# Decoder layer on one core: the head transposes move within a step of the linear-attention stage

### Which function is being tuned?

```python
q = feature_map((x @ Wq).reshape(B, S, H, D), proj)      # elu(. @ proj) + 1
k = feature_map((x @ Wk).reshape(B, S, H, D), proj)
v = (x @ Wv).reshape(B, S, H, D)
def step(carry, qkv):
    kv, ksum = carry
    kv = kv + kt[..., :, None] * vt[..., None, :]
    ksum = ksum + kt
    num = einsum('bhd,bhde->bhe', qt, kv)
    den = einsum('bhd,bhd->bh', qt, ksum) + EPS
    return (kv, ksum), num / den[..., None]
...
return out @ Wo                                           # heads joined
```

### What does the change do?

In a step of the first stage the four transposes of the normalised heads, which stood between the value products and the key projection, are issued first, ahead of the query projection, directly behind the tiles of the step before. A wait of the first group that guards their bank moves with them.

```diff
@@ -503,13 +503,15 @@
                             hi, lo = (xt_hi, xt_lo) if P_XT < p < NP - 2 else (xtn_hi, xtn_lo)
                             if p == P_XT + 1:
                                 pe.wait_ge(cur_ready, 2 * g + 2)
+                            if first and p == 2:
+
+                                pe.wait_ge(t_cp, len(T_JOBS) + 1)
+                            if not (first and p < 2):
+                                ot_transposes((p - 2) % NP, u - 2, first and p == 2)
                             if two:
                                 q_step((p + 2) % NP, u + 2, hi, lo)
                             if first and p < 2:
                                 m_product(2 + p)
-                            if first and p == 2:
-
-                                pe.wait_ge(t_cp, len(T_JOBS) + 1)
                             if first and p == 3:
                                 pe.wait_ge(p_lo, len(dests))
                                 pe.wait_ge(s_lo, 2)
@@ -521,8 +523,6 @@
                                 v_half(p, 1, xtn_hi, xtn_lo, use(g, first, last, f"v{p}"))
                             elif not last:
                                 v_half(p - GB, 0, xtn_hi, xtn_lo, use(g, first, last, f"v{p}"))
-                            if not (first and p < 2):
-                                ot_transposes((p - 2) % NP, u - 2, first and p == 2)
                             if two:
                                 k_step((p + 2) % NP, u + 2, hi, lo)
                             if p == P_XT and not last:
```

### What does the profiler show before the change?

The page is one execution under the profiler, slowest core; times in us unless marked ns, Lnnn a source line. Parts: engine busy times, 40 slices in busy tenths (PEclk is TensorE's granted clock), DMA queues, the critical chain, the costliest instruction groups (busy, mean ns, idle before and its releaser), DMA issues. The chain is left out here.

```text
span 1356.7 us, 50872 instructions
## 1 busy us (share of the span) xinstructions
PE 1308.9 (96%) x19853; PEld 1106.4 (82%) x19853; DVE 1046.3 (77%) x2486; ACT 981.4 (72%) x2066; POOL 464.1 (34%) x464
## 2 busy tenths in 40 slices
PE   8999999999999999999869999999999999999995
PEld 7788888888888888888658888888888888888884
DVE  5887777787777787777757878888887887888763
ACT  6877777777877777877547777777777767777762
POOL 2222222222222222222324354443435444444421
PEclk9999999999999999999989999999999999999997
DMA  9300000000000000000000000000000000000000
GB/s 239 90 3 1 0 0 0 0 0 0 0 0 0 0 0 0 0 0 0 2 4 8 7 13 14 13 13 11 7 13 13 14 13 13 8 11 13 13 16 16
DMA packets 43909, 19.24 MB, mean 14 GB/s; under 512 B 21915, under 2 KB 42331, under 8 KB 43867
## 3 DMA queue, kind: packets, MB, share of 16 engines
q1 hardware_dynamic: 43707, 18.61, 5.8%
q10 hardware_dynamic: 160, 0.03, 0.0%
HBM read 11.01 MB, written 4.19 MB: 11 GB/s over the span
## 5 line engine op out<-in xcount | busy, mean ns | idle before, releaser
L731 POOL TENSOR_TENSOR a_fq<-a_e_q,a_r_q 128x512 f32<-128x512 f32 x128 | 164.9, 1288 | 463.1 <-ACT a_e_q L607 463.1
L1025 POOL TENSOR_TENSOR b_pm<-b_e,b_rsum 128x1024 f32<-128x1024 f32 x64 | 122.5, 1914 | 363.0 <-DVE b_rsum L1461 363.0
L769 DVE TENSOR_TENSOR a_am<-PS,causal 128x512 f32<-128x512 f32 x256 | 164.4, 684 | 27.5 <-PE PS L423 27.5
L604 ACT ACTIVATE a_r_q<-PS 128x512 f32<-128x512 f32 x128 | 76.6, 599 | 144.9 <-PE PS L351 144.9
L787 DVE TENSOR_TENSOR a_ot_lo<-PS,a_ot_hi 128x512 fp32r<-128x512 f32 x128 | 88.5, 691 | 91.2 <-ACT a_ot_hi L626 91.1
L431 PEld LDWEIGHTS PS<-a_v,a_am 64*64 64x64 f32 x6144 | 118.9, 134 | 47.8 <-issue 47.8
L431 PE MATMUL PS<-a_v,a_am 64*64 64x65 f32 x6144 | 142.8, 222 | 6.3 <-DVE a_on L782 2.9
L1446 DVE TENSOR_TENSOR b_ot_lo<-PS,b_ot_hi 128x512 fp32r<-128x512 f32 x128 | 82.3, 685 | 59.8 <-ACT b_ot_hi L1278 58.0
L1278 ACT ACTIVATE b_ot_hi<-PS 128x512 fp32r<-128x512 f32 x128 | 69.7, 596 | 73.7 <-PE PS L1163 71.6
L1439 DVE TENSOR_TENSOR b_g_lo<-PS,b_g_hi 128x308 fp32r<-128x308 f32 x256 | 110.4, 472 | 16.0 <-ACT b_g_hi L1278 15.5
L423 PE MATMUL PS<-a_fq,a_fk 64*64 64x128 f32 (+1 forms) x4096 | 109.6, 244 | 0.4 <-issue 0.4
(11 more groups left out here) (215 smaller groups left out, 3782.1 us busy)
## 6 DMA issues: line engine op xcount, KB each, us to landing
b_v2l<-b_v_outer SPq DMA_DIRECT2D x512, 6.5 KB
CX<-in_ctx SPq DMA_DIRECT2D x1, 2464.0 KB
out_x<-X SPq DMA_DIRECT2D x16, 128.0 KB, 1.9
out_x<-X SPq DMA_DIRECT2D x32, 64.0 KB, 2.1
X<-in_x SPq DMA_DIRECT2D x2, 768.0 KB, 13.6
rawv<-in_L_attn_Wq SPq DMA_DIRECT2D x1, 512.0 KB, 4.1
rawo<-in_L_attn_Wk SPq DMA_DIRECT2D x1, 512.0 KB, 4.6
CX<-in_L_attn_Wv SPq DMA_DIRECT2D x1, 512.0 KB, 5.4
```

The lines of the kernel that those rows point to most:

```text
L731: pool.tensor_tensor(fq[:, p % 2], e_q[:], r_q[:], ALU.add).then_inc(fq_done, 1)
L769: dve.tensor_tensor(am[:, p % 2, j].rearrange("k (c e) s -> k c e s", e=2), PS[:, B_A + j, :].rearrange("k (c e s) -> k c e s", e=2, s=S), ...
L1025: pool.tensor_tensor(pm[:, q % 2].rearrange("s p i b c -> s (p i) b c"), keys, factor.broadcast_to([128, 2 * QH, 2, KM]), ALU.mult).then_i ...
```

### What were the times without the change?

| | before |
|---|---|
| median of 3 runs (lowest, highest) | 1358.61 us (1357.73, 1366.09) |
| profiled execution: time, span | 1358.54 us, 1356.7 us |
| mean granted TensorE clock | 0.989 |
| busy: TensorE products | 1308.9 us (96%) |
| busy: TensorE weight loads | 1106.4 us (82%) |
| busy: VectorE, ScalarE, GpSimd | 1046.3, 981.4, 464.1 us |

### Did it help?

The kernel now needs 1.5% more time.

| | before | after |
|---|---|---|
| median (lowest, highest), 6 runs each | 1359.44 us (1357.73, 1366.09) | 1380.51 us (1378.33, 1385.13) |
| ratio to before, 95% interval | | 1.0149 (1.0122 to 1.0176) |
| profiled execution: span, mean granted clock | 1356.7 us, 0.989 | 1376.8 us, 0.987 |
| one group of the first stage | 40.8 us | 42.0 us |

The changed kernel is slower by about 21 us; 1367 us were predicted, with 1350 to 1380 as the range. All of it lies in the first stage: the last transposes of the residual end at 686.1 us in the trace of before and at 706.7 us in that of after. A group is measured between the starts of the layer-norm transposes (line 395) of successive groups; here two of them in the timeline of after, 41.97 us apart. Before, the same line stands at 289.78 and 330.56 us, 40.78 us apart.

A forecast was written before the change was run, and what follows sets the result against it. The prediction took TensorE, almost without a pause in first-stage steps of about 4.95 us, as the bound. Losses of 0.65 us a group, about 10 us over 15 groups, with little change elsewhere, led to 1367 us, range 1350 to 1380.

The forecast's parts named there:

- The side: Whole kernel: slower, 1367 us; chances: faster by over 1% 0.10, within 1% 0.58, slower by over 1% 0.32.
- ScalarE's work behind the query projection comes 0.35 us later against the step: First stage, ScalarE: everything behind the query projection, the heads' high part too, shifts 0.35 us, and VectorE's low part as much.
- a loss behind the float32 transposes may be saved, 0.085 us a step: Key projection's second product: some 0.085 us lost at the change of operand kind may go, but mostly is not collected.
- The rival, that the saving comes and nothing is lost (1348 us): First stage: ScalarE's shift is absorbed and 0.085 us return in each of 126 steps, about 1348 us; no separate chance given.
- the loss lies in three steps with extra VectorE work, 0.35, 0.23 and 0.07 us, 0.65 us a group: Three of eight first-stage steps: late VectorE work delays the normalisation that gates the tiles; estimated 0.65 us a group.
- The sum itself: First stage: 0.65 us a group, about 10 us over 15 groups, other steps gaining or losing little; forecast 1367 us.

### Why was the prediction wrong?

The side was right (slower), and for the reason given, that ScalarE's work comes later; the size was not. Forecast were 8.4 us over the time then known of before; 21 us came, just outside the range.

The main cause is that four transposes at the head put the query projection 0.4 us later in each step. ScalarE waits for that projection with the first item of its list, so everything on the list comes later against TensorE, and TensorE meets the lateness where it needs a result of ScalarE soon: two of the eight steps, in which it waits for ScalarE to empty a bank of PSUM, lost 0.72 us of the 1.23 us a group. Three orders of the same instructions show that the lateness is the cause:

| transposes stand | ScalarE late by | group | time, ratio to before |
|---|---|---|---|
| ahead of the query projection (the change) | 0.4 us | 42.0 us | 1380.51 us, 1.0149 (1.0122 to 1.0176) |
| behind it, ahead of output product and values | 0.18 us, waiting for the values | 41.2 us | 1367.62 us, 1.0059 (1.0042 to 1.0077) |
| behind query projection and values, ahead of the output product | none | 40.7 us | 1361.16 us, 1.0008 (0.9991 to 1.0024) |

In the last row the transposes still come earlier than before the change, so their early place costs next to nothing there. The three rows do not test the very head of the step without lateness, which this kernel cannot have. But steps 5 to 7 of the changed kernel, with the transposes at the head and no later tiles, were as long as before (point two below), so the head itself cost nothing there.

Point by point:

- That ScalarE's work behind the query projection comes 0.35 us later against the step: right, it was 0.4 us, since the transposes take 0.38 to 0.41 us up to the query projection where they took 0.35 us up to the key projection.
- That a loss behind the float32 transposes may be saved, 0.085 us a step, but is mostly not collected: right. Steps 5 to 7 took 4.953, 4.956 and 4.957 us, against 4.955, 4.953 and 4.954. The key projection's second product comes 0.28 us behind its first, not at 0.235 us, where the first now waits for ScalarE's read of the query projection; in step 3, where that read is mostly in time, it comes at 0.23 us. The transposes give back the rest at their new place. The rival, that the saving comes and nothing is lost (1348 us), therefore did not come about.
- That the loss lies in three steps with extra VectorE work, 0.35, 0.23 and 0.07 us, 0.65 us a group: this is the step that failed. It followed ScalarE's lateness along one path only, from the high part of the heads over VectorE to the normalisation. Step 1 lost 0.28 us that way. Step 0 lost 0.20 us, 0.11 us of it because the transposes at its head wait for the low part, and 0.06 us because they take longer there. Step 2 lost nothing from the third group on, since tiles that start late in step 1 give VectorE that time back. The sum missed the other path: ScalarE also empties the bank of PSUM into which TensorE writes the values, and in steps 3 and 4 the transposes of layer norm and residual go to that bank right behind the key projection. They came 1.02 and 1.10 us behind it, not 0.79 us, and those two steps lost 0.72 us a group, some 11 us in all, more than the whole forecast. Of the 0.72 us, 0.54 us are this wait; the rest is mostly head transposes that take up to 0.06 us longer and tiles that start up to 0.06 us later behind the waiting transposes. The code says so ahead of any run: both transposes wait on the same semaphore that the values' copy raises, and in the trace of before that copy ended at 335.85 us, 0.1 us ahead of the residual's transposes at 335.95.
- The sum itself: 0.65 us over 15 groups are about 10 us, and the forecast stands 8.4 us above the time of before; the prediction does not say what took off the difference, which is small beside the miss.
- The waits are not a sum of parts that can be taken away one by one. With VectorE's statistics moved ahead of the low part, 0.42 us left step 1 and 0.41 us came up in step 2. With the transposes of steps 3 and 4 at their old place both steps were whole again, but the head of step 3 met ScalarE's late copies, and 1374.4 us remained. With ScalarE's exponential moved out of the way in steps 3 and 4 the wait on the bank fell to 0.85 us behind the key projection, but that move itself made the normalisation of step 4 0.5 us later, and a group gained 0.2 us of 1.2. Only the orders that took the lateness itself away brought the time back. The Trainium skill, "Perfetto Trace Analysis", section "Optimization Strategy", says that the same gap coming back on the engine that should be saturated can mean too little buffer space. Here such gaps did stand at a shared PSUM bank, but an order without the lateness closed them with the same banks (a group of 40.7 us), so more space was not needed.

### What carries over to other kernels?

Before work is moved ahead of an instruction on the bottleneck engine, ask which other engine begins its list with that instruction's result: all of that engine's list moves with it, and every place where the bottleneck engine meets a result of the list within the shift has to be looked up, buffers that it frees included, not only data. Where two or three such results come within a few tenths of a microsecond of need, removing one wait shows the next; put the work behind the instructions that feed the other engines instead. Here that order lost nothing, and it gained nothing either.

### What was not expected of the hardware?

- The four transposes take longer behind the 64x64 tiles than behind the 128x512 products: 0.38 to 0.41 us up to the next product, against 0.35 us. The Trainium skill, "TensorEngine Tiling (Array Packing)", section "Key Properties", says that a change of tiling mode drains TensorE; the trace agrees with a loss at this change, without showing that it is a drain.
- In the group ahead of the loop TensorE stood idle once ahead of its value tiles, with no releaser that the profile shows: 3.71 us in the kernel that moves the values alone, 3.43 us in the one with the later exponential, 1.88 us with the transposes behind query projection and values, 0.52 us before. It does not go with the place of the transposes, and what causes it was not tried. Such a pause is part of a kernel's time but not of its later groups, which are therefore given beside the times.
